# A fused cross-attention and feed-forward kernel: segment and fraction taken from one shifted word, and GpSimd's sums released by their slopes alone

## The chip, the cores and the metric

The kernel runs on one core of a Trainium2 chip. The metric is device time in microseconds (us) of one execution. The core's engines run side by side and meet at semaphores: TensorE (PE) for matrix products, VectorE (DVE), ScalarE (ACT), GpSimd (POOL) for element-wise work, and SyncE (SP), whose queue starts most transfers. A semaphore is a counter: one engine's instruction raises it, another engine's instruction waits for a value. Within an engine, instructions run in the order in which they are written.

## What is computed

Inputs are `x` and a context of 64 x 64 tokens with 128 features each. The first half adds multi-head cross-attention of the layer-normed `x` to `x`. The second half, where the change lies, adds a feed-forward layer to the result:

```
h   = layernorm(x) @ w1 + b1            # 128 -> 512
h   = round(h * 256) / 256
y   = interp(h, X, gelu(X))             # X = -4 .. 4 in steps of 1/4, 33 points; exact gelu at the points
y   = h where h > 4, 0 where h < -4
y   = round(y * 256) / 256
out = round((y @ w2 + b2) * 256) / 256
x   = x + out
```

In units of 1/256, a step of 1/4 is 64. So the rounded hidden value is an integer whose upper bits name the segment of the piecewise line and whose low six bits are the place within it: `y = gelu(lo) + (gelu(lo + 1/4) - gelu(lo)) * fraction / 64`.

## The kernel before, in words

The 4,096 tokens lie in 32 tiles of 128. The attention half goes through them two tiles at a time, in steps. The feed-forward half goes through eight **groups** of four tiles (512 tokens). The 512 hidden features of a group are split into two **units** of 256, unit 0 and unit 1; a unit is a tile of 128 partitions x 1,024 elements. The order on each engine is written out by hand, as loops over groups in the block of that engine; there is no scheduler.

For one unit, the stages are these (names as in the code):

- TensorE multiplies into PSUM (`hidden`, L1193); ScalarE adds a large constant, so that the float `hz` holds the rounded integer in its low mantissa bits (`round_hidden`, L603).
- VectorE takes two bitwise ANDs from `hz`: the **segment** `seg0` (the low six bits cleared, `f_segment`, L914) and the **fraction** `frac` (only the low six bits, `f_fraction`, L920).
- ScalarE looks up gelu at both ends of the segment: `gelu_low` (L611) into `g_lo`, one of three buffers in SBUF, and `gelu_high` (L619) into `g_hi`, two banks of PSUM that all units share.
- VectorE forms the **rise** `g_hi - g_lo` (`f_rise`, L927) and the **slope** product `g_hi * frac / 64` into `y_raw` (`f_slope`, L935). Both read one operand from PSUM and one from SBUF.
- GpSimd adds `g_lo` to `y_raw`: the **sum** (`f_interpolate`, L476). The sum of the very last unit is made by VectorE (L998).
- VectorE rounds (`f_round`, L941) into `act_q`, TensorE multiplies by `w2` (`down`, L1208), ScalarE rounds (L624), and VectorE adds to `x` once per group (`f_out`, L947).

VectorE interleaves units. In `group(gr)` (L949) it runs, in this order: rise and slope of unit 0; round of unit 1 of the group before; segment and fraction of unit 0 of the next group; rise and slope of unit 1; `f_out` of the group before; round of unit 0; segment and fraction of unit 1 of the next group. In groups 1 and 2, two small layer-norm instructions (L723) stand between segment and fraction.

GpSimd's sum waits for its slope and, besides, for a later instruction of VectorE: the fraction of the same unit of the next group (`frac_ready`, L473), and in the last group a round (L475). It doesn't use that instruction's result.

Of the kernel before, what the change touches and what calls it, by code (L numbers as in the profile page):

```python
# [67 lines left out]
FIX = 256.0  # L68


ROUND = 12582912.0
SEG = 64


def xattn_ffn(nc, x_d, ctx_d, wq_d, bq_d, wkv_d, bkv_d, gq_d, gk_d, w1_d, b1_d, w2_d, b2_d, out_d):
# [19 lines left out]
    with ctx:  # L95
        def sb(name, shape, dt=F32):
            return ctx.enter_context(nc.sbuf_tensor(name, shape, dt))
# [9 lines left out]
        rms_eps = sb("rms_eps", [P, 1])  # L107
        round_c = sb("round_c", [P, 1])
        round_out = sb("round_out", [P, 1])
        gelu_lo = sb("gelu_lo", [P, 1])  # L110
        gelu_hi = sb("gelu_hi", [P, 1])
        wq_raw = sb("wq_raw", [P, DIM])
        wq_c = sb("wq_c", [P, DIM])
        wkv_raw = sb("wkv_raw", [P, 2, DIM])
# [79 lines left out]

        x2T = [sb(f"x2T{k}", [P, GTOK]) for k in range(2)]
        hz = [sb(f"hz{u}", [P, UW]) for u in range(UNITS)]
        seg0 = [sb(f"seg0{u}", [P, UW]) for u in range(UNITS)]
        frac = [sb(f"frac{u}", [P, UW], I32) for u in range(UNITS)]
        g_lo = [sb(f"g_lo{k}", [P, UW]) for k in range(3)]
        y_raw = [sb(f"y_raw{u}", [P, UW]) for u in range(UNITS)]  # L200
        act_q = [sb(f"act_q{u}", [P, UW // GTOK, GTOK]) for u in range(UNITS)]
# [7 lines left out]
        g_hi = banks_p[:, 512:1536]  # L209
# [4 lines left out]
        def bank_s(i):  # L214
# [18 lines left out]
            seg_ready frac_ready glo_ready ghi_ready rise_ready slope_done gelu0_done gelu1_done actq0_ready actq1_ready
# [22 lines left out]
        def guarded(eng, tile_stages, before=None):  # L256

            eng.wait_ge(S["bound_sq_ready"], 1)
            bits = eng.value_load(bound_sq[0:1, 0:1].bitcast(I32))
            with eng.If(bits > SAFE_BITS):  # L260
                if before is not None:
                    before()
                with eng.Fori(0, TILES) as t:
                    tile_stages(t)
                eng.wait_ge(S["g_done"], TILES + 1)

        def tok(step_or_group, tile, tiles_per):

            return bass.ds((step_or_group * tiles_per + tile) * P, P)
# [74 lines left out]
        def _(pool):  # L344
            g = nc.gpsimd
            g.memset(ident[:], 0.0).then_inc(S["identity_set"], 1)
            pool.wait_ge(S["identity_set"], 1)
            g.affine_select(out=ident[:], in_=ident[:], compare_op=ALU.not_equal, fill=1.0, base=0,
                            pattern=[[-1, P]], channel_multiplier=1).then_inc(S["identity_ready"], 1)
# [25 lines left out]
            def norms(i):  # L375
# [92 lines left out]
            def f_interpolate(gr, u):  # L468

                n = UNITS * gr + u  # L470
                wait(pool, "slope_done", n + 1)
                if gr + 1 < GROUPS:
                    wait(pool, "frac_ready", n + UNITS + 1)  # L473
                else:
                    wait(pool, "actq1_ready", gr)  # L475
                g.tensor_tensor(y_raw[u][:], g_lo[n % 3][:], y_raw[u][:], ALU.add).then_inc(S[f"gelu{u}_done"], 1)  # L476

            step(STEPS + 1)
# [9 lines left out]
        def _(act):  # L488
            a = nc.scalar
# [108 lines left out]
            def round_hidden(gr, u):  # L598

                n = UNITS * gr + u  # L600
                wait(act, "h_proj", n + 1)
                wait(act, "frac_ready", n - 1)
                a.activation(hz[u][:], banks_s[u][:], ACT.Identity, bias=round_c[:]).then_inc(S["hz_ready"], 1)  # L603

            def gelu_low(gr, u):

                n = UNITS * gr + u
                wait(act, "seg_ready", n + 1)
                if n >= 3:
                    wait(act, f"gelu{(n - 3) % 2}_done", (n - 3) // 2 + 1)  # L610
                a.activation(g_lo[n % 3][:], seg0[u][:], ACT.Gelu, bias=gelu_lo[:], scale=1.0 / FIX).then_inc(S["glo_ready"], 1)  # L611

            def gelu_high(gr, u):

                n = UNITS * gr + u
                wait(act, "slope_done", n)
                if n == 0:
                    act.wait_ge(S["hz_first"], 2)
                a.activation(g_hi, seg0[u][:], ACT.Gelu, bias=gelu_hi[:], scale=1.0 / FIX).then_inc(S["ghi_ready"], 1)  # L619

            def round_out_ff(gr):

# [49 lines left out]
        def _(dve):  # L672
            v = nc.vector
            for dst, value in ((rms_eps, RMS_EPS), (round_c, ROUND), (round_out, ROUND / FIX),
                               (gelu_lo, -ROUND / FIX), (gelu_hi, (SEG - ROUND) / FIX)):
                v.memset(dst[:], value).then_inc(S["setup_dve"], 1)
            v.memset(one_row[:], 1.0).then_inc(S["one_set"], 1)
            for ones in (xn[:, :, DIM - 1], xn_guard[:, :, DIM - 1], xn2_all[:].rearrange("p (t d) -> p t d", d=DIM)[:, :, DIM - 1]):
# [223 lines left out]
            def round_first(u):  # L902

                dve.wait_ge(S["h_proj"], u + 1)
                v.tensor_scalar(hz[u][:], g_hi, ROUND, None, ALU.add).then_inc(S["hz_first"], 1)

            def f_segment(gr, u):

                n = UNITS * gr + u
                dve.wait_ge(S["hz_first"], min(n + 1, UNITS))  # L910
                wait(dve, "hz_ready", n + 1 - UNITS)
                wait(dve, "ghi_ready", n - 1)
                wait(dve, "glo_ready", n - 1)
                v.tensor_scalar(seg0[u][:].bitcast(I32), hz[u][:].bitcast(I32), -SEG, None, ALU.bitwise_and).then_inc(S["seg_ready"], 1)  # L914

            def f_fraction(gr, u):

                n = UNITS * gr + u
                wait(dve, "slope_done", n - 1)
                v.tensor_scalar(frac[u][:], hz[u][:].bitcast(I32), SEG - 1, None, ALU.bitwise_and).then_inc(S["frac_ready"], 1)  # L920

            def f_rise(gr, u):

# [5 lines left out]
            def f_slope(gr, u):  # L929

                n = UNITS * gr + u
                wait(dve, "rise_ready", n + 1)
                wait(dve, "frac_ready", n + 1)
                wait(dve, f"actq{u}_ready", gr)
                v.scalar_tensor_tensor(y_raw[u][:], g_hi, 1.0 / SEG, frac[u][:], ALU.mult, ALU.mult).then_inc(S["slope_done"], 1)  # L935

            def f_round(gr, u):

# [36 lines left out]
            f_segment(0, 0)  # L975
            f_fraction(0, 0)
# [336 lines left out]
```

## Time and profile before

| | |
|---|---|
| median of 3 runs (lowest to highest) | 206.3 us (206.11 to 209.85) |
| the profiled execution, and its span | 205.79 us, 204.0 us |
| busy in the span: PE, DVE, ACT, POOL | 164.8, 170.0, 134.3, 107.4 us |

The span runs from the first instruction to the last; the profiled execution's own time is 1.79 us longer. All rows come from this execution, with times in us from the start of the span. The attention half ends and the feed-forward half begins between about 105 and 123 us; from 152.8 to 189.8 us there are four groups that repeat alike, and from 189.8 us on the last group and the end. A timeline's row gives an instruction's start and length; the next instruction of the engine can start a little before the length shown is over.

### The profile page before, as it was taken

The page shows a single profiled execution, that of the slowest core. Times are in us where ns is not written, and L with a number is a line of the kernel's source. Part 1 is how long each engine was busy: PE and PEld are TensorE (multiplying, and loading weights), DVE is VectorE, ACT ScalarE, POOL GpSimd, SP SyncE. Part 2 cuts the span into 40 slices and gives each one's busy share as a digit, 9 for nine tenths or more (in the row PEclk, how much of TensorE's full clock was granted, in tenths as well). Part 3 has the DMA queues.
Part 4 walks back from the last instruction along what each step waited for, and adds up shares of the span by engine and source line. Part 5 has one row for each costly group of instructions (what it writes and reads, how often), then busy time and mean ns, then how long its engine had stood idle before and what let it go on. Part 6 is the DMA issues. An engine that isn't in the chain of part 4 may idle for free.

```text
span 204.0 us, 7418 instructions
## 1 busy us (share of the span) xinstructions
PE 164.8 (81%) x3011; PEld 125.3 (61%) x3011; DVE 170.0 (83%) x321; ACT 134.3 (66%) x216; POOL 107.4 (53%) x136
## 2 busy tenths in 40 slices
PE   7839569997999999789998598457979898874593
PEld 2618558886877777678866455435656656453593
DVE  5573585678999999888998739979999999999891
ACT  4332364886887677678865868667878888868411
POOL 8172614676776666666743333564445555544530
PEclk9975787999999999999999999999999999999969
DMA  4335175699978976665999000000010101010103
GB/s 102 106 105 103 51 153 102 154 175 186 173 163 100 162 143 139 138 92 106 97 118 106 3 3 2 3 0 29 22 51 2 55 0 51 0 51 0 55 0 103
DMA packets 48694, 16.34 MB, mean 80 GB/s; under 512 B 34994, under 2 KB 48403, under 8 KB 48660
## 3 DMA queue, kind: packets, MB, share of 16 engines
q1 hardware_dynamic: 47956, 15.66, 41.9%
q8 instruction: 24, 0.39, 0.9%
q10 hardware_dynamic: 704, 0.21, 0.4%
q14 instruction: 10, 0.08, 0.2%
HBM read 5.37 MB, written 2.10 MB: 37 GB/s over the span
## 4 chain that ended last, share of the span: by engine, by line
DVE 37%; PE 28%; issue 16%; POOL 10%; DMA 3%; ACT 3%; DVEq 1%; SPq 1%; POOLq 0%; ACTq 0%
POOL y_raw L476 8%; DVE frac L920 5%; DVE xn_all L723 5%; PE banks_p L1115 4%; DVE banks_p L927 4%; DVE v_blk L757 3%; DVE qk_hat L736 3%; PE banks_p L1084 3%; DMA x_all<-in_x_dram 3%; PE banks_p L1070 3%; DVE act_q L941 3%; PE banks_p L1075 3%; DVE y_raw L935 3%; PE banks_p L1080 2%; PE banks_s L1099 2%
## 5 line engine op out<-in xcount | busy, mean ns | idle before, releaser
L476 POOL TENSOR_TENSOR y_raw<-g_lo,y_raw 128x1024 f32<-128x1024 f32 x15 | 35.4, 2360 | 32.2 <-DVE frac L920 31.3
L537 ACT ACTIVATE probs<-banks_s 128x512 f32<-128x512 f32 x64 | 35.7, 598 | 3.8 <-PE banks_s L1099 3.8
L1208 PEld LDWEIGHTS banks_p<-w,act_q 128*128 128x128 f32 x224 | 27.7, 198 | 12.1 <-DVE act_q L941 11.9
L1208 PE MATMUL banks_p<-w,act_q 128*128 128x128 f32 x224 | 29.2, 285 | 6.7 <-DVE act_q L941 6.7
L1193 PE MATMUL banks_s<-x2T,w 128*128 128x512 f32 x56 | 26.6, 596 | 0.8 <-ACT x2T L596 0.8
L611 ACT ACTIVATE g_lo<-seg,gelu_lo 128x1024 f32<-128x1024 f32 x16 | 18.4, 1149 | 8.3 <-DVE seg L914 8.2
L619 ACT ACTIVATE banks_p<-seg,gelu_hi 128x1024 f32<-128x1024 f32 x16 | 17.9, 1118 | 8.3 <-DVE y_raw L935 8.3
L729 DVE TENSOR_REDUCE ms<-qk_sq 128x64 f32<-128x512 f32 x16 | 10.9, 681 | 13.0 <-ACT qk_sq L512 11.7
L1115 PE MATMUL banks_p<-probs,v_blk 128*32 128x64 f32 x1024 | 18.1, 221 | 3.8 <-DVE attn L769 3.0
L362 POOL TENSOR_TENSOR xn<-x_all,stats 128x254 f32<-128x254 f32 x15 | 13.9, 925 | 12.9 <-PE banks_p L1046 7.7
L1115 PEld LDWEIGHTS banks_p<-probs,v_blk 128*32 128x32 f32 x1024 | 15.3, 110 | 8.7 <-issue 6.9
L417 POOL TENSOR_TENSOR parts<-qk_hat,parts 128x512 f16<-128x512 f32 x16 | 18.6, 1161 | 3.3 <-DVE parts L745 3.3
L935 DVE SCALAR_TENSOR_TENSOR y_raw<-banks_p,frac 128x1024 f32<-128x1024 f32 x16 | 19.6, 1225 | 0.5
L927 DVE TENSOR_TENSOR banks_p<-banks_p,g_lo 128x1024 f32<-128x1024 f32 x16 | 19.6, 1226 | 0.4 <-ACT banks_p L619 0.4
L424 POOL TENSOR_TENSOR x_all<-x_all,attn 128x256 f32<-128x256 f32 x16 | 12.5, 781 | 11.7 <-DVE attn L769 11.7
L366 POOL TENSOR_TENSOR xn<-xn,rms_inv 128x254 f32<-128x254 f32 x12 | 7.3, 609 | 18.4 <-ACT rms_inv L527 18.4
L512 ACT ACTIVATE qk_sq<-banks_p 128x512 f32<-128x512 f32 x16 | 9.6, 597 | 11.1 <-PE banks_p L1075 11.1
L1031 PE MATMUL banks_p<-b_parts,pick 128*128 128x256 f16 (+1 forms) x20 | 6.4, 321 | 12.3 <-DVE act_q L941 10.5
L521 ACT ACTIVATE ms_ln<-ms,rms_eps 128x68 f32<-128x68 f32 (+2 forms) x16 | 5.6, 351 | 15.8 <-DVE ms L729 15.8
L757 DVE TENSOR_TENSOR v_blk<-banks_p,bv_rep 64x256 f32<-64x256 f32 x32 | 13.4, 418 | 2.6 <-PE banks_p L1084 2.1
L603 ACT ACTIVATE hz<-banks_s,round_c 128x1024 f32<-128x1024 f32 x14 | 15.3, 1095 | 0.0
L723 DVE TENSOR_SCALAR xn_all<-x_all,stats,rms_inv 128x127 f32<-128x127 f32 x22 | 14.8, 710 | 0.0
(112 smaller groups left out, 360.6 us busy)
## 6 DMA issues: line engine op xcount, KB each, us to landing
x_all<-in_x_dram SPq DMA_DIRECT2D x16, 128.0 KB, 3.4
c_in<-in_ctx_dram SPq DMA_DIRECT2D x16, 128.0 KB, 3.5
out_dram<-x_all SPq DMA_DIRECT2D x7, 256.0 KB, 2.3
partsT<-parts SPq DMA_TRANSPOSE x32, 4.1
w<-in_L_ffn_w_dram SPq DMA_DIRECT2D x2, 256.0 KB, 4.8
w_last<-in_L_ffn_w_dram SPq DMA_DIRECT2D x1, 256.0 KB, 4.5
out_dram<-x_all SPq DMA_DIRECT2D x2, 128.0 KB, 1.9
wkv_raw<-in_L_xattn_Wkv_dram ACTq DMA_DIRECT2D x1, 128.0 KB, 2.9
```

Of the source, the lines that this page charges most:

```text
L417: g.tensor_tensor(low_slot[s % 2], qk_hat[:].rearrange("p w t (h d) -> p w (t h) d", d=DH), high_slots[s % 2][:, :, :, 0, :], ALU.subtract ...
L476: g.tensor_tensor(y_raw[u][:], g_lo[n % 3][:], y_raw[u][:], ALU.add).then_inc(S[f"gelu{u}_done"], 1)
L537: a.activation(probs[s % 2][i][:].rearrange("p t g n -> p (t g n)"), bank_s(i), ACT.Exp).then_inc(S["probs_ready"], 1)
L611: a.activation(g_lo[n % 3][:], seg0[u][:], ACT.Gelu, bias=gelu_lo[:], scale=1.0 / FIX).then_inc(S["glo_ready"], 1)
L619: a.activation(g_hi, seg0[u][:], ACT.Gelu, bias=gelu_hi[:], scale=1.0 / FIX).then_inc(S["ghi_ready"], 1)
L723: v.tensor_scalar(xn2_all[:, tok(s, t, 2)][:, 0:DIM - 1], x_all[:, tok(s, t, 2)][:, 0:DIM - 1], st[:, 2 + t, 1:2], rs[:, 2 + t:3 + t], ALU ...
L757: v.tensor_tensor(v_blk[s % VB][rows, :, :, half, 0:DH], bank_x[rows, 0:4 * 64].rearrange("p (b q d) -> p b q d", b=4, d=DH), bv_rep[rows, ...
L927: v.tensor_tensor(g_hi, g_hi, g_lo[n % 3][:], ALU.subtract).then_inc(S["rise_ready"], 1)
L935: v.scalar_tensor_tensor(y_raw[u][:], g_hi, 1.0 / SEG, frac[u][:], ALU.mult, ALU.mult).then_inc(S["slope_done"], 1)
L1115: last = t_.matmul(bank_o[ROWS * i:ROWS * i + ROWS, c0:c0 + 64], v_blk[s % VB][:, 2 * t + b, 2 * i + gg, :, :].rearrange("p h e -> p (h e) ...
L1193: last = t_.matmul(banks_s[u][:, GTOK * c:GTOK * (c + 1)], w1[:, f0:f0 + P], x2T[gr % 2][:], start=True, stop=True)
L1208: last = t_.matmul(out, act_q[u][:, c, P * t:P * t + P], w2[:, CH // UNITS * u + c, :], start=False, stop=(u == UNITS - 1 and t == GT - 1 ...
```

## The change

Segment and fraction become two halves of one 32-bit word. One VectorE instruction shifts `hz` left by ten bits (`f_split`, L921 of the changed file). Its upper 16 bits, read as a signed integer, are the segment's number; its lower 16 bits, read unsigned, are the fraction times 1,024. ScalarE's two look-ups read the upper halves, and the slope reads the lower halves, each with a stride of two 16-bit elements; their scales and biases change to match. GpSimd's sum waits for its slope alone.

```diff
-        seg0 = [sb(f"seg0{u}", [P, UW]) for u in range(UNITS)]
-        frac = [sb(f"frac{u}", [P, UW], I32) for u in range(UNITS)]
+        split = [sb(f"split{u}", [P, UW], I32) for u in range(UNITS)]
...
+        def segment(u):
+
+            return split[u][:].bitcast(I16).rearrange("p (n w) -> p n w", w=2)[:, :, 1]
+
+        def fraction(u):
+
+            return split[u][:].bitcast(U16).rearrange("p (n w) -> p n w", w=2)[:, :, 0]
...
                 n = UNITS * gr + u
                 wait(pool, "slope_done", n + 1)
-                if gr + 1 < GROUPS:
-                    wait(pool, "frac_ready", n + UNITS + 1)
-                else:
-                    wait(pool, "actq1_ready", gr)
                 g.tensor_tensor(y_raw[u][:], g_lo[n % 3][:], y_raw[u][:], ALU.add).then_inc(S[f"gelu{u}_done"], 1)
...
-                a.activation(g_lo[n % 3][:], seg0[u][:], ACT.Gelu, bias=gelu_lo[:], scale=1.0 / FIX).then_inc(S["glo_ready"], 1)
+                a.activation(g_lo[n % 3][:], segment(u), ACT.Gelu, bias=gelu_low_at[:], scale=SEG / FIX).then_inc(S["glo_ready"], 1)
...
-                v.tensor_scalar(seg0[u][:].bitcast(I32), hz[u][:].bitcast(I32), -SEG, None, ALU.bitwise_and).then_inc(S["seg_ready"], 1)
-
-            def f_fraction(gr, u):
-
-                n = UNITS * gr + u
                 wait(dve, "slope_done", n - 1)
-                v.tensor_scalar(frac[u][:], hz[u][:].bitcast(I32), SEG - 1, None, ALU.bitwise_and).then_inc(S["frac_ready"], 1)
+                v.tensor_scalar(split[u][:], hz[u][:].bitcast(I32), SHIFT, None, ALU.logical_shift_left).then_inc(S["split_ready"], 1)
...
-                v.scalar_tensor_tensor(y_raw[u][:], g_hi, 1.0 / SEG, frac[u][:], ALU.mult, ALU.mult).then_inc(S["slope_done"], 1)
+                v.scalar_tensor_tensor(y_raw[u][:], g_hi, 1.0 / (SEG << SHIFT), fraction(u), ALU.mult, ALU.mult).then_inc(S["slope_done"], 1)
```

On VectorE, one repeating group of the feed-forward half stands like this before, from the round of unit 1 of the group before to the last fraction (`gelu0_done` and `gelu1_done` are raised by GpSimd's sums):

```order
L941 TENSOR_SCALAR act_q<-y_raw 128x1024 [waits ff_proj,gelu1_done]
L914 TENSOR_SCALAR seg<-hz 128x1024 [waits ghi_ready,glo_ready,hz_ready,hz_first]
L920 TENSOR_SCALAR frac<-hz 128x1024 [waits slope_done]
L927 TENSOR_TENSOR banks_p<-banks_p,g_lo 128x1024 [waits glo_ready,ghi_ready]
L935 SCALAR_TENSOR_TENSOR y_raw<-banks_p,frac 128x1024 [waits actq1_ready,frac_ready,rise_ready]
L947 SCALAR_TENSOR_TENSOR x_all<-banks_p,x_all 128x512 [waits ffr_ready]
L941 TENSOR_SCALAR act_q<-y_raw 128x1024 [waits actq0_used,gelu0_done]
L914 TENSOR_SCALAR seg<-hz 128x1024 [waits ghi_ready,glo_ready,hz_ready,hz_first]
L920 TENSOR_SCALAR frac<-hz 128x1024 [waits slope_done]
```

and like this with the change:

```order
L942 TENSOR_SCALAR act_q<-y_raw 128x1024 [waits ff_proj,gelu1_done]
L921 TENSOR_SCALAR split<-hz 128x1024 [waits glo_ready,ghi_ready,slope_done,hz_ready,hz_first]
L928 TENSOR_TENSOR banks_p<-banks_p,g_lo 128x1024 [waits glo_ready,ghi_ready]
L936 SCALAR_TENSOR_TENSOR y_raw<-banks_p,split 128x1024 [waits actq1_ready,split_ready,rise_ready]
L948 SCALAR_TENSOR_TENSOR x_all<-banks_p,x_all 128x512 [waits ffr_ready]
L942 TENSOR_SCALAR act_q<-y_raw 128x1024 [waits actq0_used,gelu0_done]
L921 TENSOR_SCALAR split<-hz 128x1024 [waits glo_ready,ghi_ready,slope_done,hz_ready,hz_first]
```

Each pair of ANDs has become one shift at the place of the first; nothing else on VectorE moved.

On GpSimd, the sums of the last three groups (from unit 1 of group 5 on) stand like this before:

```order
L476 TENSOR_TENSOR y_raw1<-g_lo2,y_raw1 128x1024 [waits frac_ready,slope_done]
L476 TENSOR_TENSOR y_raw0<-g_lo0,y_raw0 128x1024 [waits frac_ready,slope_done]
L476 TENSOR_TENSOR y_raw1<-g_lo1,y_raw1 128x1024 [waits frac_ready,slope_done]
L476 TENSOR_TENSOR y_raw0<-g_lo2,y_raw0 128x1024 [waits actq1_ready,slope_done]
L95 UNCONDITIONAL_BRANCH
```

and like this with the change:

```order
L482 TENSOR_TENSOR y_raw1<-g_lo2,y_raw1 128x1024 [waits slope_done]
L482 TENSOR_TENSOR y_raw0<-g_lo0,y_raw0 128x1024 [waits slope_done]
L482 TENSOR_TENSOR y_raw1<-g_lo1,y_raw1 128x1024 [waits slope_done]
L482 TENSOR_TENSOR y_raw0<-g_lo2,y_raw0 128x1024 [waits slope_done]
L98 UNCONDITIONAL_BRANCH
```

The sums stand in the same order; the second semaphore is gone from each of the fifteen.

## Rows read from the trace of the kernel before

**Rows 1.** Windows: us, busy us by engine (instructions), granted clock, DMA share, GB/s.

```profile
152.80:189.80 37.00, 29.78 (x171) 20.58 (x169) 36.15 (x46) 29.84 (x32) 18.91 (x8) 1.00 0.10 29
189.80:204.00 14.20, 8.72 (x61) 8.02 (x59) 9.55 (x14) 3.32 (x5) 4.70 (x2) 0.88 0.14 41
```

**Rows 2.** Timeline, VectorE and GpSimd, one group: start, length, engine, line, operation [idle before].

```profile
156.65 0.69 DVE L920 TENSOR_SCALAR frac<-hz 128x1024 int32<-128x1024 int32 x1
157.25 1.23 DVE L927 TENSOR_TENSOR banks_p<-banks_p,g_lo 128x1024 f32<-128x1024 f32 x1
157.48 2.37 POOL L476 TENSOR_TENSOR y_raw<-g_lo,y_raw 128x1024 f32<-128x1024 f32 x1 [2.08 <-DVE frac L920]
158.51 1.23 DVE L935 SCALAR_TENSOR_TENSOR y_raw<-banks_p,frac 128x1024 f32<-128x1024 f32 x1
159.65 0.68 DVE L947 SCALAR_TENSOR_TENSOR x_all<-banks_p,x_all 128x512 f32<-128x512 f32 x1
160.25 0.68 DVE L941 TENSOR_SCALAR act_q<-y_raw 128x1024 f32<-128x1024 f32 x1
160.84 0.69 DVE L914 TENSOR_SCALAR seg<-hz 128x1024 int32<-128x1024 int32 x1
161.45 0.69 DVE L920 TENSOR_SCALAR frac<-hz 128x1024 int32<-128x1024 int32 x1
162.05 1.23 DVE L927 TENSOR_TENSOR banks_p<-banks_p,g_lo 128x1024 f32<-128x1024 f32 x1
...
171.29 1.23 DVE L927 TENSOR_TENSOR banks_p<-banks_p,g_lo 128x1024 f32<-128x1024 f32 x1
```

**Rows 3.** Chain of waits in the same group: start, length, what held the end.

```profile
158.51 1.03 DVE y_raw L935
160.25 0.68 DVE act_q L941
...
162.28 2.37 POOL y_raw L476
```

**Rows 4.** Waits from 152.8 to 189.8: waiter, awaited, us in total, times, longest.

```profile
POOL y_raw L476 <- DVE frac L920: 18.1, 8, 2.4
```

**Rows 5.** Timeline, VectorE and GpSimd, 129.7 to 132.2.

```profile
129.74 0.68 DVE L941 TENSOR_SCALAR act_q<-y_raw 128x1024 f32<-128x1024 f32 x1
129.91 1.10 POOL L424 TENSOR_TENSOR x_all<-x_all,attn 128x256 f32<-128x256 f32 x1 [0.77 <-DVE attn L769]
130.34 1.22 DVE L914 TENSOR_SCALAR seg<-hz 128x1024 int32<-128x1024 int32 x1
131.48 0.68 DVE L920 TENSOR_SCALAR frac<-hz 128x1024 int32<-128x1024 int32 x1
```

**Rows 6.** Timeline, GpSimd and VectorE, 47.7 to 49.2.

```profile
47.70 1.15 POOL L417 TENSOR_TENSOR parts<-qk_hat,parts 128x512 f16<-128x512 f32 x1
47.71 1.50 DVE L723 TENSOR_SCALAR xn_all<-x_all,stats,rms_inv 128x127 f32<-128x127 f32 x2
```

**Rows 7.** By line: shortest/median/longest ns, first and last start, forms.

```profile
L424 POOL TENSOR_TENSOR x_all<-x_all,attn x16: 722/736/1110, 40.5 to 129.9; 128x256 f32<-128x256 f32 x16
L723 DVE TENSOR_SCALAR xn_all<-x_all,stats,rstd x10: 329/341/346, 110.5 to 147.1; 128x127 f32<-128x127 f32 x10
L905 DVE TENSOR_SCALAR hz<-banks_p x2: 1206/1208/1209, 107.2 to 113.0; 128x1024 f32<-128x1024 f32 x2
L745 DVE CAST parts<-qk_hat x16: 693/733/1075, 14.1 to 104.5; 128x1024 f16<-128x1024 f32 x16
```

**Rows 8.** Timeline, GpSimd, the power of the variance, twice.

```profile
109.44 1.03 POOL L393 TENSOR_TENSOR rstd<-var_eps,minus_half 128x2 f32<-128x2 f32 x1
...
113.48 0.70 POOL L393 TENSOR_TENSOR rstd<-var_eps,minus_half 128x2 f32<-128x2 f32 x1
```

**Rows 9.** Timeline, TensorE, sixteen products of one unit, twice.

```profile
189.02 1.95 PE L1208 MATMUL banks_p<-w,act_q 128*128 128x128 f32 x16
193.14 3.25 PE L1208 MATMUL banks_p<-w,act_q 128*128 128x128 f32 x16 [2.17 <-DVE act_q L941]
```

More of the change, by code:

```diff
@@ L36 @@
 I32 = mybir.dt.int32
+I16 = mybir.dt.int16
+U16 = mybir.dt.uint16
 ALU = mybir.AluOpType
@@ L72 @@
 SEG = 64
+SHIFT = 10
 def xattn_ffn(nc, x_d, ctx_d, wq_d, bq_d, wkv_d, bkv_d, gq_d, gk_d, w1_d, b1_d, w2_d, b2_d, out_d):
@@ L109, in xattn_ffn @@
         round_out = sb("round_out", [P, 1])
-        gelu_lo = sb("gelu_lo", [P, 1])
-        gelu_hi = sb("gelu_hi", [P, 1])
+        gelu_low_at = sb("gelu_low_at", [P, 1])
+        gelu_high_at = sb("gelu_high_at", [P, 1])
         wq_raw = sb("wq_raw", [P, DIM])
@@ L232, in xattn_ffn @@
             ln2_stats xn2_ready x2_t x2_t_copied hz_first h_proj hz_ready
[L233 removed]
+            split_ready glo_ready ghi_ready rise_ready slope_done gelu0_done gelu1_done actq0_ready actq1_ready
             actq0_used ff_proj ffr_ready y_ready y_stored tail_sum tail_act tail_proj tail_rounded tail_ready""".split()
@@ L601, in round_hidden @@
                 wait(act, "h_proj", n + 1)
-                wait(act, "frac_ready", n - 1)
+                wait(act, "split_ready", n - 1)
                 a.activation(hz[u][:], banks_s[u][:], ACT.Identity, bias=round_c[:]).then_inc(S["hz_ready"], 1)
@@ L607, in gelu_low @@
                 n = UNITS * gr + u
-                wait(act, "seg_ready", n + 1)
+                wait(act, "split_ready", n + 1)
                 if n >= 3:
                     wait(act, f"gelu{(n - 3) % 2}_done", (n - 3) // 2 + 1)
-                a.activation(g_lo[n % 3][:], seg0[u][:], ACT.Gelu, bias=gelu_lo[:], scale=1.0 / FIX).then_inc(S["glo_ready"], 1)
+                a.activation(g_lo[n % 3][:], segment(u), ACT.Gelu, bias=gelu_low_at[:], scale=SEG / FIX).then_inc(S["glo_ready"], 1)
             def gelu_high(gr, u):
@@ L618, in gelu_high @@
                     act.wait_ge(S["hz_first"], 2)
-                a.activation(g_hi, seg0[u][:], ACT.Gelu, bias=gelu_hi[:], scale=1.0 / FIX).then_inc(S["ghi_ready"], 1)
+                a.activation(g_hi, segment(u), ACT.Gelu, bias=gelu_high_at[:], scale=SEG / FIX).then_inc(S["ghi_ready"], 1)
             def round_out_ff(gr):
@@ L674, in _ @@
             for dst, value in ((rms_eps, RMS_EPS), (round_c, ROUND), (round_out, ROUND / FIX),
-                               (gelu_lo, -ROUND / FIX), (gelu_hi, (SEG - ROUND) / FIX)):
+                               (gelu_low_at, 0.0), (gelu_high_at, SEG / FIX)):
                 v.memset(dst[:], value).then_inc(S["setup_dve"], 1)
@@ L905, in round_first, with f_split @@
                 v.tensor_scalar(hz[u][:], g_hi, ROUND, None, ALU.add).then_inc(S["hz_first"], 1)
-            def f_segment(gr, u):
+            def f_split(gr, u):
                 n = UNITS * gr + u
@@ L932, in f_slope @@
                 wait(dve, "rise_ready", n + 1)
-                wait(dve, "frac_ready", n + 1)
+                wait(dve, "split_ready", n + 1)
                 wait(dve, f"actq{u}_ready", gr)
-                v.scalar_tensor_tensor(y_raw[u][:], g_hi, 1.0 / SEG, frac[u][:], ALU.mult, ALU.mult).then_inc(S["slope_done"], 1)
+                v.scalar_tensor_tensor(y_raw[u][:], g_hi, 1.0 / (SEG << SHIFT), fraction(u), ALU.mult, ALU.mult).then_inc(S["slope_done"], 1)
             def f_round(gr, u):
@@ L954, in group @@
                 if gr + 1 < GROUPS:
-                    f_segment(gr + 1, 0)
+                    f_split(gr + 1, 0)
                     if 1 <= gr <= 2:
                         norm_x2(STEPS - 3 + gr)
-                    f_fraction(gr + 1, 0)
                 f_rise(gr, 1)
@@ L966, in group @@
                 if gr + 1 < GROUPS:
-                    f_segment(gr + 1, 1)
-                    f_fraction(gr + 1, 1)
+                    f_split(gr + 1, 1)
                 if gr == 0:
@@ L974, in _ @@
             ln2_statistics(STEPS - 5)
-            f_segment(0, 0)
-            f_fraction(0, 0)
+            f_split(0, 0)
             norm_x2(STEPS - 5)
@@ L980, in _ @@
             round_first(1)
-            f_segment(0, 1)
-            f_fraction(0, 1)
+            f_split(0, 1)
             norm_x2(STEPS - 4)
```

## The prediction

> **What bounds the kernel now.** I read the feed-forward half, the only part that the change touches. First come the windows [rows 1]: over four repeating groups of 37.00 us VectorE is busy for 36.15, TensorE for 29.78, ScalarE for 29.84, GpSimd for 18.91. VectorE sets the pace there. The timeline of one group [rows 2] gives that pace: unit 1's rise starts at 157.25, unit 0's at 162.05, and unit 0's of the group after at 171.29, so a group takes 171.29 - 162.05 = 9.24 us, all of it VectorE instructions back to back. The chain of waits [rows 3] goes through the slope, the round and then GpSimd's sum, which lasts 2.37 and is over as the next round begins. The waits [rows 4] show GpSimd idle for 18.1 us before eight sums, each time for a fraction. The timeline shows what this wait does: the sum of 157.48 runs beside the rise of 157.25 and the slope of 158.51, which have one operand in PSUM, and of the two keep their 1.23 each; it is over when the round of 160.25 comes. No sum stands beside a round, a segment or a fraction.
>
> What happens where they do meet is seen earlier in the program, in two places. At 47.70 [rows 6] a GpSimd instruction of 1.15 us and VectorE's first of two L723, an instruction with all operands in SBUF, start together: the pair takes 1.50 where one alone takes 0.34 [rows 7], so the first stood until GpSimd was done. And at 129.74 [rows 5] a round starts; GpSimd's residual add starts at 129.91, takes 1.10 where its median is 0.74 [rows 7], and is over at 131.01; it really began at 131.01 - 0.74 = 130.27, 0.53 after the round did. The segment that follows the round at 130.34 takes 1.22 in place of 0.69 and is over 0.55 after GpSimd. So each holds the other up for its whole length, and a waiting GpSimd instruction goes ahead of VectorE's next.
>
> **What the change removes.** The ANDs become one shift per unit. Instructions of this kind follow each other 0.60 to 0.61 apart (160.84, 161.45, 162.05 in [rows 2]), so 2 x 0.60 per group go from VectorE. No shift stands in the trace. The nearest row below is the AND, same operand shapes and places: 0.69; I take it. The end above is one element at a time, as from PSUM, 1.21 L905 in [rows 7]. The Trainium skill (VectorE: DVE Perf Modes, "What auto-detection actually checks") says that the faster mode is chosen by where the operands lie and by their shapes, not by the operation; by that the shift takes the AND's price; no run here shows it yet.
>
> Reading 16-bit halves: no row reads such a stride. The nearest is a cast that writes 16-bit parts from 32-bit values, 0.69 to a median of 0.73 L745 in [rows 7] against 0.69 for the AND, so I take nothing, with ends of nothing and 0.05 per slope (16 of them, 0.8 us at most). The slope has an operand in PSUM, which leaves no reason for a gain. ScalarE's look-ups have the same ends, off the path: ScalarE is busy for 29.84 / 4 = 7.46 of a group.
>
> **What it moves: the sums.** Without the second wait, a sum starts right behind its slope, where VectorE's next instructions are those with all operands in SBUF. I write out a repeating group with the durations of [rows 2] and these distances, also from there: an independent instruction starts 0.09 before the end of the one ahead (slope's end 159.74, next at 159.65), the slope 0.03 behind its rise, a sum 0.14 behind the instruction it waits for (157.34 to 157.48). Counting from the start of unit 0's slope:
>
> Slope 0.00 to 1.23. Round of unit 1 from 1.14. The sum of unit 0 is issued at 1.37, but the round is ahead; by [rows 5] it gets going 0.53 after the round's start, at 1.67, and lasts 2.36 to 4.03. The split is issued at 1.74, stands until 4.03 and ends 0.55 later, at 4.58. Rise of unit 1 from 4.49 to 5.72, slope from 5.75 to 6.98; nothing is in their way. The sum of unit 1 goes at 7.12, to 9.48. `f_out` may start at 6.89; one operand is in PSUM, so it runs beside the sum. The round of unit 0 is issued at 7.5 to 8.1, stands until 9.48, ends at 10.03. Split of unit 1 from 9.94, rise from 10.54, next slope at 11.80.
>
> A group takes 11.80 in place of 9.24: 1.20 are saved, and two stalls, of 2.3 behind the first sum and of some 1.5 to 2.0 behind the second, come in; +2.56. Others keep pace: `f_out` hangs on the products after the first round (1.83 + 2.05), and on ScalarE, which looks up behind the split (4.62 to 5.77), rounds a unit (1.09) and then `f_out`'s input (0.65), about 7.5; the round behind it stands until 9.48 anyway. TensorE has 29.78 / 4 = 7.45 of work per group.
>
> **The sum.** Between unit 0's rise of group 1 (132.4) and that of group 7 (189.8) lie six such intervals; groups 1 and 2 hold two L723 more, before as after. 6 x 2.56 = 15.4. In group 0 a fraction goes from VectorE's path without a sum coming in its way, the one at 131.48 [rows 5]: -0.60 (unit 0's fraction of that group gives nothing, since the rise behind it then waits for ScalarE). At the head, the first fraction held up GpSimd's power of the variance: 1.03 at 109.44, 0.70 at 113.48 [rows 8], -0.33, say -0.35; a table load and the last probabilities on ScalarE take the rest. The ends there are 0 and -0.9. In the last group nothing is split, and its sum follows a round as before: 0. So 15.4 - 0.60 - 0.35 = +14.4, and 205.79 + 14.4 = 220.2. The profiled execution lies 0.5 below the median of the runs, 206.3. I predict **220**, and 217 to 224 for this case.
>
> **The rivals.**
> 1. The two don't hold each other up at this place, and a sum runs freely beside round and split. Then VectorE needs 9.24 - 1.20 = 8.04 per group, TensorE's 7.45 and ScalarE's 7.46 fit beside it: 6 x -1.2 - 0.95 = -8.2, 198. Against it speak [rows 5] and [rows 6]; for it only that no row has just this pair. It decides from the point at which a group takes less than 9.24, that is, where the two stalls together stay under 1.20. Chance 0.07. The Trainium skill (SBUF — State Buffer, "Who interferes with whom") calls the port pair that the two engines share an exclusive lock, held for a whole instruction; by that this rival cannot occur.
> 2. VectorE keeps its turn: the split goes directly behind the round, and the sum only then, at 1.74 + 0.53 = 2.27, to 4.63. It runs beside rise (2.34) and slope (3.60 to 4.83) and costs nothing; the second sum still holds the round, from 4.97 to 7.33; the next slope is at 9.65. 6 x 0.41 - 0.95 = +1.5: 207, no change. For it: the split is issued with no wait of its own. Against it: at 130.34 [rows 5] a segment in just that place came second, though in one instance. Chance 0.09. That skill section also says that the order of issue decides; the sum is issued at 1.37, the split at 1.74, and by that the sum goes first.
> 3. The shift takes 1.21 and doesn't meet GpSimd: split from 1.74 to 2.95, rise, slope 4.13 to 5.36, second sum 5.50 to 7.86, round 8.41, split 9.53, next slope 10.71. 6 x 1.47 - 0.35 = +8.5: 214. For it: no row has a shift. Chance 0.05.
> 4. TensorE's clock falls. It was granted 1.00 in the repeating groups and 0.88 in the last stretch [rows 1], where sixteen products took 3.25 behind an idle stretch of 2.17 in place of 1.95 [rows 9]. With 11.80 a group, TensorE waits longer. If 1.3 came onto the path in each of six groups, +7.8 more: 228. Against it: 4.3 of a group are then free on TensorE. Chance 0.07.
>
> **How the numbers follow.** The forecast has 0.72, the rivals 0.07, 0.09, 0.05 and 0.07. The range of 212 to 227 takes in the forecast with the ends of its unknown costs, rival 3 and the smaller outcomes of rival 4; it leaves out rivals 1 and 2, 0.16, and the rest of 4. About 2% (4 us) is what a measurement of this kernel can tell from no change: faster is below 202, slower above 210. Faster is rival 1, not quite all of it, 0.06; within is rival 2, 0.09; slower is the rest, 0.85.
>
> **What would show it.** In the changed profile, in the repeating groups: unit 0's rises 11.8 apart; half of the splits, those of unit 0, at 2.8 and those of unit 1 at 0.69; half of the rounds at 1.9 to 2.5; half of the sums at 2.7, since they are issued while a round runs, and half at 2.37; VectorE shown busy throughout though much of it stands. Rises 8 apart and rounds of 0.69 beside a sum would mean rival 1; 9.7 apart with all splits short, rival 2; splits at 1.2, rival 3; a granted clock well under 1.00 with rises over 12 apart, rival 4. A slope longer than 1.28 would show that the 16-bit operand is not free.

## The result, and the profile after

The changed kernel took 220.81 us in the median of 4 runs (218.5 to 222.0), against 207.76 for the kernel before (206.11 to 209.85, 4 runs). The ratio is 1.067, with a 95% interval of 1.050 to 1.084: slower. (Ratios here leave out runs more than 1.5% above the fastest of their kernel, so where runs spread widely they can differ from the quotient of the medians.) The profiled execution took 218.5 us with a span of 216.7; 12.7 us of span were added.

In the profile after, one repeating group looks like this (timeline, VectorE and GpSimd, from one rise of unit 0 to the next; L928 is the rise, L936 the slope, L942 the round, L921 the split, L948 `f_out`, L482 the sum):

```profile
167.50 1.22 DVE L928 TENSOR_TENSOR banks_p<-banks_p,g_lo 128x1024 f32<-128x1024 f32 x1
168.76 1.23 DVE L936 SCALAR_TENSOR_TENSOR y_raw<-banks_p,split 128x1024 f32<-128x1024 f32 x1
169.90 0.68 DVE L942 TENSOR_SCALAR act_q<-y_raw 128x1024 f32<-128x1024 f32 x1
170.06 2.73 POOL L482 TENSOR_TENSOR y_raw<-g_lo,y_raw 128x1024 f32<-128x1024 f32 x1 [3.63 <-DVE y_raw L936]
170.50 2.84 DVE L921 TENSOR_SCALAR split<-hz 128x1024 int32<-128x1024 int32 x1
173.27 1.22 DVE L928 TENSOR_TENSOR banks_p<-banks_p,g_lo 128x1024 f32<-128x1024 f32 x1
174.52 1.22 DVE L936 SCALAR_TENSOR_TENSOR y_raw<-banks_p,split 128x1024 f32<-128x1024 f32 x1
175.82 2.35 POOL L482 TENSOR_TENSOR y_raw<-g_lo,y_raw 128x1024 f32<-128x1024 f32 x1 [3.03 <-DVE y_raw L936]
176.11 0.69 DVE L948 SCALAR_TENSOR_TENSOR x_all<-banks_p,x_all 128x512 f32<-128x512 f32 x1 [0.37 <-ACT banks_p L630]
176.72 2.00 DVE L942 TENSOR_SCALAR act_q<-y_raw 128x1024 f32<-128x1024 f32 x1
178.65 0.68 DVE L921 TENSOR_SCALAR split<-hz 128x1024 int32<-128x1024 int32 x1
179.25 1.22 DVE L928 TENSOR_TENSOR banks_p<-banks_p,g_lo 128x1024 f32<-128x1024 f32 x1
```

The rises of unit 0 stand at 167.50 and 179.25, 11.75 apart, where they were 9.24 apart before [rows 2]. The work has not grown: rise and slope still take 1.23. Two instructions do the stretching. The split of 170.50 takes 2.84, and it ends 0.55 after the sum of 170.06, which ends at 172.79. The round of 176.72 takes 2.00 and ends 0.55 after the sum of 175.82, at 178.17. The other split and the other round take 0.68. The first sum shows 2.73 where the second has 2.35: it was issued while the round of 169.90 ran, and had to wait for it. Before, the sum of 157.48 lay beside a rise and a slope, and held nothing up [rows 2].

In the chain of waits, the two stretched instructions now stand where the sum stood before [rows 3]:

```profile
170.50 2.85 DVE split L921
...
176.72 2.00 DVE act_q L942
```

GpSimd no longer waits for a fraction [rows 4] but for the slope, as the change says, and it waits longer, because slopes come less often. ScalarE's look-ups wait 17.8 for splits in the same eight units (waits from 155.8 to 202.7; waiter, awaited, us in total, times, longest):

```profile
POOL y_raw L482 <- DVE y_raw L936: 26.6, 8, 3.6
ACT g_lo L617 <- DVE split L921: 17.8, 8, 2.5
```

The windows show the trap in reading such a profile by busy time (us, busy us by engine, granted clock, DMA share, GB/s; first four groups, then two of them apart, then the end):

```profile
155.76:202.72 46.96, 31.88 (x169) 23.95 (x168) 45.22 (x37) 29.15 (x31) 20.31 (x8) 0.91 0.08 23
167.50:179.25 11.75, 9.39 (x48) 7.19 (x47) 11.31 (x11) 7.38 (x8) 5.08 (x2) 0.88 0.08 24
179.25:190.99 11.74, 7.38 (x43) 5.12 (x43) 11.31 (x11) 7.38 (x8) 5.08 (x2) 1.00 0.08 22
202.72:216.70 13.98, 10.30 (x67) 9.81 (x65) 9.43 (x14) 3.82 (x5) 2.74 (x1) 0.81 0.14 39
```

VectorE is "busy" for 45.22 of 46.96 us, nearly as full as before [rows 1], although it has two instructions fewer per group. An instruction that stands still for the other engine counts as busy; only its length, against that of its short twin, tells.

What the change's own parts cost (shortest, median and longest ns by line; first and last start; forms):

```profile
L921 DVE TENSOR_SCALAR split<-hz x16: 669/688/2857, 106.2 to 202.1; 128x1024 int32<-128x1024 int32 x16
L936 DVE SCALAR_TENSOR_TENSOR y_raw<-banks_p,split x16: 1224/1225/1226, 120.9 to 207.7; 128x1024 f32<-128x1024 f32 x16
L617 ACT ACTIVATE g_lo<-split,gelu_low_at x16: 1137/1148/1151, 114.3 to 202.8; 128x1024 f32<-128x1024 int16 x16
L625 ACT ACTIVATE banks_p<-split,gelu_high_at x16: 1108/1118/1119, 115.8 to 205.2; 128x1024 f32<-128x1024 int16 x16
```

A split that nobody holds takes 0.69 like the AND it replaces. The slope with a 16-bit operand takes 1.22 to 1.23, and the look-ups take what they took, 1.15 and 1.12.

### The profile page after: what moved, and what is told of

The parts are those of the page before. It is cut to its first block, busy times and chain, and to the rows that moved or that the text cites. A ratio compares the mean times of both kernels' runs of the same rounds, so it can differ in the third digit from the quotient of the medians.

```text
span 216.7 us, 7387 instructions
## 1 busy us (share of the span) xinstructions
PE 171.4 (79%) x3011; PEld 133.0 (61%) x3011; DVE 184.6 (85%) x305; ACT 133.2 (61%) x216; POOL 109.3 (50%) x136
## 4 chain that ended last, share of the span: by engine, by line
DVE 37%; issue 22%; PE 21%; ACT 6%; POOL 5%; DMA 5%; SPq 2%; DVEq 1%; POOLq 0%; ACTq 0%
DVE act_q L942 7%; DVE split L921 6%; DVE banks_p L928 6%; DVE xn_all L729 3%; PE banks_p L1112 3%; DVE v_blk L763 3%; PE banks_p L1081 3%; PE banks_p L1067 3%; DVE qk_hat L742 3%; DMA x_all<-in_x_dram 2%; PE banks_p L1072 2%; DVE y_raw L936 2%; DMA partsT<-parts 2%; PE banks_s L1096 2%; PE banks_p L1077 2%
## 5 line engine op out<-in xcount | busy, mean ns | idle before, releaser
L482 POOL TENSOR_TENSOR y_raw<-g_lo,y_raw 128x1024 f32<-128x1024 f32 x15 | 37.5, 2502 | 43.5 <-DVE y_raw L936 43.5
L1205 PEld LDWEIGHTS banks_p<-w,act_q 128*128 128x128 f32 x224 | 35.3, 243 | 5.7 <-DVE act_q L942 3.9
L617 ACT ACTIVATE g_lo<-split,gelu_low_at 128x1024 f32<-128x1024 int16 x16 | 18.4, 1148 | 31.1 <-DVE split L921 31.1
L1205 PE MATMUL banks_p<-w,act_q 128*128 128x128 f32 x224 | 35.5, 328 | 2.1 <-DVE act_q L942 2.1
L921 DVE TENSOR_SCALAR split<-hz 128x1024 int32<-128x1024 int32 x16 | 24.4, 1527 | 0.2
L942 DVE TENSOR_SCALAR act_q<-y_raw 128x1024 f32<-128x1024 f32 x15 | 21.2, 1413 | 1.0 <-POOL y_raw L482 1.0
L1028 PEld LDWEIGHTS banks_p<-b_parts,pick 128*128 128x128 f16 x20 | 1.9, 96 | 29.8 <-issue 22.1
L936 DVE SCALAR_TENSOR_TENSOR y_raw<-banks_p,split 128x1024 f32<-128x1024 f32 x16 | 19.6, 1225 | 0.5
L928 DVE TENSOR_TENSOR banks_p<-banks_p,g_lo 128x1024 f32<-128x1024 f32 x16 | 19.5, 1220 | 0.6 <-ACT banks_p L625 0.6
L1112 PE MATMUL banks_p<-probs,v_blk 128*32 128x64 f32 x1024 | 17.9, 221 | 2.6 <-DVE attn L775 1.9
L372 POOL TENSOR_TENSOR xn<-x_all,stats 128x254 f32<-128x254 f32 x15 | 13.2, 882 | 13.2 <-PE banks_p L1043 8.8
L1112 PEld LDWEIGHTS banks_p<-probs,v_blk 128*32 128x32 f32 x1024 | 15.2, 110 | 7.3 <-ACT probs L543 3.9
L625 ACT ACTIVATE banks_p<-split,gelu_high_at 128x1024 f32<-128x1024 int16 x16 | 17.9, 1117 | 2.4 <-DVE y_raw L936 2.3
```

Source lines behind the costliest of these rows:

```text
L617: a.activation(g_lo[n % 3][:], segment(u), ACT.Gelu, bias=gelu_low_at[:], scale=SEG / FIX).then_inc(S["glo_ready"], 1)
L625: a.activation(g_hi, segment(u), ACT.Gelu, bias=gelu_high_at[:], scale=SEG / FIX).then_inc(S["ghi_ready"], 1)
L921: v.tensor_scalar(split[u][:], hz[u][:].bitcast(I32), SHIFT, None, ALU.logical_shift_left).then_inc(S["split_ready"], 1)
L928: v.tensor_tensor(g_hi, g_hi, g_lo[n % 3][:], ALU.subtract).then_inc(S["rise_ready"], 1)
L936: v.scalar_tensor_tensor(y_raw[u][:], g_hi, 1.0 / (SEG << SHIFT), fraction(u), ALU.mult, ALU.mult).then_inc(S["slope_done"], 1)
L942: v.tensor_scalar(act_q[u][:].rearrange("p c n -> p (c n)"), y_raw[u][:], ROUND / FIX, ROUND / FIX, ALU.add, ALU.subtract).then_inc(S[f"ac ...
```

## The experiments

Three theories were to be told apart. **A**: an instruction of VectorE with all operands in SBUF (a split, an AND or a round, 0.69 for 1,024 columns) and a GpSimd sum do not run side by side: one stands until the other is over, so the freed sums stop splits and rounds. **B**: the shift or its 16-bit halves are what is slow. **C**: the two engines share a port's speed and slow each other while they overlap. In all that follows, "groups" are the distances between unit 0's rises in the four repeating groups of the profiled execution.

**The shift with the wait kept.** The changed kernel, with GpSimd's second wait put back:

```diff
                 wait(pool, "slope_done", n + 1)
+                if gr + 1 < GROUPS:
+                    wait(pool, "split_ready", n + UNITS + 1)
+                else:
+                    wait(pool, "actq1_ready", gr)
```

> The shifted word stays; GpSimd's sum waits again for a later VectorE instruction (the split of the same unit of the next group; in the last group the round). Theory A (the two engines hold each other up): sums run beside rise and slope again, so splits and rounds are all near 0.69. Written out like the prediction's group: slope 0.00, round 1.14, split 1.74, rise 2.35, slope 3.61, f_out about 5.2 (it waits for ScalarE), round 5.8, split 6.4, rise 7.0, next slope 8.3, plus some 0.2 where the round waits for its sum: unit 0's rises 8.3 to 8.6 apart, and 199 to 202 us, faster than both. Theory B (the shift or the 16-bit halves are what became slow, not the early sum): the splits stay at 2.8, groups near 11.7, 218 to 222 us.

Measured: 200.82 us in the median of 12 runs (199.23 to 204.53), groups of 8.51. The timeline of VectorE and GpSimd, round to `f_out`:

```profile
161.76 0.69 DVE L946 TENSOR_SCALAR act_q<-y_raw 128x1024 f32<-128x1024 f32 x1 [0.15 <-POOL y_raw L486]
162.37 0.68 DVE L925 TENSOR_SCALAR split<-hz 128x1024 int32<-128x1024 int32 x1
162.97 1.22 DVE L932 TENSOR_TENSOR banks_p<-banks_p,g_lo 128x1024 f32<-128x1024 f32 x1
163.20 2.36 POOL L486 TENSOR_TENSOR y_raw<-g_lo,y_raw 128x1024 f32<-128x1024 f32 x1 [1.47 <-DVE split L925]
164.23 1.22 DVE L940 SCALAR_TENSOR_TENSOR y_raw<-banks_p,split 128x1024 f32<-128x1024 f32 x1
165.82 0.69 DVE L952 SCALAR_TENSOR_TENSOR x_all<-banks_p,x_all 128x512 f32<-128x512 f32 x1 [0.37 <-ACT banks_p L634]
```

The split behind the round takes 0.68, and the sum lies beside rise and slope as before the change. Against the kernel before on that chip the median is lower by 4.6 us (205.38, 17 runs), while the ratio is 0.995 (0.986 to 1.003), unclear: the 17 runs of the kernel before spread from 200.73 to 209.10, and the ratio rests on the two lowest of them. The kernel was run again below for that reason. For the cause it decides at once: the shift alone is not slow, and B falls.

Not every group gains by it. Group 1 takes 11.50 and group 2 takes 10.62, where they took 10.61 and 9.76 before. In these two groups a pair of small layer-norm instructions stood between segment and fraction, ahead of the sum (this row is from the kernel before):

```profile
137.12 0.60 DVE L723 TENSOR_SCALAR xn_all<-x_all,stats,rstd 128x127 f32<-128x127 f32 x2
```

Now it stands behind the split, and the split lets the sum go:

```profile
133.20 2.67 DVE L733 TENSOR_SCALAR xn_all<-x_all,stats,rstd 128x127 f32<-128x127 f32 x2
133.43 2.36 POOL L486 TENSOR_TENSOR y_raw<-g_lo,y_raw 128x1024 f32<-128x1024 f32 x1 [1.48 <-DVE split L925]
```

So a third kind of instruction with all operands in SBUF stands beside a sum, as A has it, and the wait as it is kept here doesn't protect these two groups.

**Two ANDs without the wait.** The other part alone: the kernel before, without GpSimd's second wait.

```diff
                 wait(pool, "slope_done", n + 1)
-                if gr + 1 < GROUPS:
-                    wait(pool, "frac_ready", n + UNITS + 1)
-                else:
-                    wait(pool, "actq1_ready", gr)
```

> The kernel before with its two ANDs, and only GpSimd's second wait taken away. Theory A: slope 0.00, round 1.14, sum 1.67 to 4.03, segment stands until 4.58, fraction 5.2, rise 5.1, slope 6.35, second sum 7.7 to 10.1, round stands until 10.6, segment and fraction to 11.8, next slope 13.0: unit 0's rises 13.0 apart, segments of unit 0 at 2.8, 228 to 232 us, slower than the change. Theory B: no shift, so nothing is slow: groups of 9.2, 204 to 208 us.

Measured: 228.05 us in the median of 4 runs (225.83 to 231.31), ratio 1.125 (1.090 to 1.159), groups of 12.93 where 13.0 was expected. The timeline shows the same two places as with the change (L910 is the segment, L937 the round, L472 the sum):

```profile
163.17 2.73 POOL L472 TENSOR_TENSOR y_raw<-g_lo,y_raw 128x1024 f32<-128x1024 f32 x1 [4.24 <-DVE y_raw L931]
163.61 2.84 DVE L910 TENSOR_SCALAR seg<-hz 128x1024 int32<-128x1024 int32 x1
...
169.53 2.35 POOL L472 TENSOR_TENSOR y_raw<-g_lo,y_raw 128x1024 f32<-128x1024 f32 x1 [3.63 <-DVE y_raw L931]
169.97 2.46 DVE L937 TENSOR_SCALAR act_q<-y_raw 128x1024 f32<-128x1024 f32 x1
```

So the whole loss hangs on the early sums, with or without a shift: 12.93 - 9.24 = 3.69 per group without it. With the shift it is 11.74 - 8.51 = 3.23 against the shift with the wait kept.

**Half sums.** The changed kernel, with the sum over 512 of 1,024 columns; the other half of the sum is left out:

```diff
-                g.tensor_tensor(y_raw[u][:], g_lo[n % 3][:], y_raw[u][:], ALU.add)
+                half = slice(0, UW // 2)
+                g.tensor_tensor(y_raw[u][:, half], g_lo[n % 3][:, half], y_raw[u][:, half], ALU.add)
```

> The changed kernel, but GpSimd adds only the first 512 of 1,024 columns of a unit (the other half of the sum is left out). Theory A: the stalls shrink with the length of the sum, 2.36 to about 1.2: sum 1.67 to 2.85, split ends 3.4, rise 3.3, slope 4.6, second sum 5.9 to 7.1, round 7.7, split 8.3, next slope 9.4: groups of 9.2 to 9.6, splits of unit 0 near 1.7, rounds of unit 0 near 0.8. Theory C (the engines share a port's speed, each slowed while they overlap, rather than one standing still): a split and a round would still be stretched by about the same factor, with splits and rounds at intermediate lengths on both units. Theory B: no change against 11.7.

Measured: 201.65 us in one run, groups of 9.58. The timeline of the two places (L943 the round, L922 the split, L483 the sum):

```profile
159.56 0.68 DVE L943 TENSOR_SCALAR act_q<-y_raw 128x1024 f32<-128x1024 f32 x1
159.73 1.65 POOL L483 TENSOR_TENSOR y_raw<-g_lo,y_raw 128x512 f32<-128x512 f32 x1 [3.63 <-DVE y_raw L937]
160.16 1.76 DVE L922 TENSOR_SCALAR split<-hz 128x1024 int32<-128x1024 int32 x1
...
164.41 1.27 POOL L483 TENSOR_TENSOR y_raw<-g_lo,y_raw 128x512 f32<-128x512 f32 x1 [3.03 <-DVE y_raw L937]
165.31 0.92 DVE L943 TENSOR_SCALAR act_q<-y_raw 128x1024 f32<-128x1024 f32 x1
```

A sum alone takes 1.27 (A had 1.2), the split of unit 0 takes 1.76 (1.7 expected) and the round of unit 0 takes 0.92 (0.8). The split is over 0.54 after its sum's end (161.38 to 161.92), as in the full kernel, where it is 0.55: the split's end follows the sum's end at the same distance, whether the sum is long or short. Against C speaks the other side. The round of 159.56 takes 0.68 though a sum is issued beside it, so it isn't slowed. That sum shows 1.65, 0.38 more than the one that finds nothing running (1.27); in the full kernel the two are 2.73 and 2.35, 0.38 apart as well, though the split lies beside the longer sum for 1.1 us more. So a sum waits for the round and is not slowed by the split that stands beside it; with a shared speed it would be. Groups of 9.58 lie at the upper end of what A gave.

**Only unit 1's sums free.** The sum of unit 0 waits for the split behind its slope:

```diff
                 wait(pool, "slope_done", n + 1)
+                if u == 0 and gr + 1 < GROUPS:
+                    wait(pool, "split_ready", n + UNITS + 1)
```

> The changed kernel, but the sum of unit 0 waits for the split that follows its slope; the sum of unit 1 stays free. This is the order of the prediction's second rival made by hand. Theory A: all splits near 0.69 and only the rounds of unit 0 stand (about 2.0 to 2.5): slope 0.00, split 1.74, sum 2.5 to 4.9, slope 3.6, second sum 5.0 to 7.3, round ends 7.9, split 8.5, next slope 9.65: groups of 9.6 to 9.8, 207 to 210 us. Theory B: splits stay at 2.8 and groups at 11.7.

Measured: 208.56 us in the median of 4 runs (207.74 to 210.21), ratio 1.032 (1.016 to 1.049), groups of 9.66 to 9.79. The timeline (L923 the split, L484 the sum, L950 `f_out`, L944 the round):

```profile
168.24 0.69 DVE L923 TENSOR_SCALAR split<-hz 128x1024 int32<-128x1024 int32 x1
169.07 2.37 POOL L484 TENSOR_TENSOR y_raw<-g_lo,y_raw 128x1024 f32<-128x1024 f32 x1 [4.90 <-DVE split L923]
171.61 2.36 POOL L484 TENSOR_TENSOR y_raw<-g_lo,y_raw 128x1024 f32<-128x1024 f32 x1 [0.17 <-DVE y_raw L938]
172.89 0.69 DVE L950 SCALAR_TENSOR_TENSOR x_all<-banks_p,x_all 128x512 f32<-128x512 f32 x1 [1.36 <-ACT banks_p L632]
173.50 1.02 DVE L944 TENSOR_SCALAR act_q<-y_raw 128x1024 f32<-128x1024 f32 x1
```

The time and the groups are as expected, by another path in part. The split is short, and the second sum still holds the round. But in this group `f_out` first waited 1.36 for ScalarE, so the round stood for only the rest of the sum, which ends at 173.97, and shows 1.02, not 2.0 to 2.5. It is like this in two of the four groups, where TensorE's granted clock was 0.83 and 0.82. In the other two it was 0.99 and 1.00; there `f_out` waits 0.17 and the round shows 2.20, as expected. In all four the round ends some 0.55 behind the sum. The prediction's second rival is this order; 9.65 was worked out for it, and the changed kernel with its 11.75 is seen not to take it.

**Four buffers for the shifted word.** This one goes after a step that missed (next section). With four buffers in turn, a split no longer waits for the slope just ahead of it (look-ups and slope then read buffer `n % 4`):

```diff
-        split = [sb(f"split{u}", [P, UW], I32) for u in range(UNITS)]
+        split = [sb(f"split{k}", [P, UW], I32) for k in range(2 * UNITS)]
...
-                wait(dve, "ghi_ready", n - 1)
-                wait(dve, "glo_ready", n - 1)
-                wait(dve, "slope_done", n - 1)
-                v.tensor_scalar(split[u][:], hz[u][:].bitcast(I32), SHIFT, None, ALU.logical_shift_left).then_inc(S["split_ready"], 1)
+                wait(dve, "ghi_ready", n - 3)
+                wait(dve, "glo_ready", n - 3)
+                wait(dve, "slope_done", n - 3)
+                v.tensor_scalar(split[n % 4][:], hz[u][:].bitcast(I32), SHIFT, None, ALU.logical_shift_left).then_inc(S["split_ready"], 1)
```

> The changed kernel with four buffers for the shifted word in place of two, so that a split need not wait for the slope just ahead of it; the sums stay free. It tests why group 0 took 10.6 us (unit 0's rise to the next) where 8.9 was forecast. Theory A: in group 0 the split stands directly behind its slope and waited for it, so the freed sum was issued first and held it for 2.3. Without that wait the split is issued 0.09 before the slope's end, ahead of the sum: a split of 0.69 there and group 0 at 8.7 to 9.1. The repeating groups stay at 11.7 to 11.8, since a round stands between slope and split there; in all 1 to 2.5 us less than the change. Rival: the split of group 0 waits for ScalarE's rounding of its input, and then it stays at 2.8 and group 0 at 10.6.

Measured: 216.29 us in the median of 4 runs (214.15 to 217.47), groups of 11.74, and group 0 at 8.88 where the changed kernel has 10.59. The profiled execution took 216.8, 1.7 less than that of the changed kernel (218.5), which is what group 0 gives; the medians of the two were not measured side by side. In the changed kernel, group 0 shows slope, sum, split and rise like this:

```profile
120.86 1.22 DVE L936 SCALAR_TENSOR_TENSOR y_raw<-banks_p,split 128x1024 f32<-128x1024 f32 x1
122.16 2.36 POOL L482 TENSOR_TENSOR y_raw<-g_lo,y_raw 128x1024 f32<-128x1024 f32 x1 [1.90 <-DVE y_raw L936]
122.22 2.86 DVE L921 TENSOR_SCALAR split<-hz 128x1024 int32<-128x1024 int32 x1
124.99 1.22 DVE L928 TENSOR_TENSOR banks_p<-banks_p,g_lo 128x1024 f32<-128x1024 f32 x1
```

and with four buffers like this:

```profile
120.89 1.22 DVE L936 SCALAR_TENSOR_TENSOR y_raw<-banks_p,split 128x1024 f32<-128x1024 f32 x1
122.03 0.68 DVE L921 TENSOR_SCALAR split<-hz 128x1024 int32<-128x1024 int32 x1
122.19 2.75 POOL L482 TENSOR_TENSOR y_raw<-g_lo,y_raw 128x1024 f32<-128x1024 f32 x1 [1.90 <-DVE y_raw L936]
123.30 1.23 DVE L928 TENSOR_TENSOR banks_p<-banks_p,g_lo 128x1024 f32<-128x1024 f32 x1 [0.59 <-ACT banks_p L625]
```

The slope of 120.86 ends at 122.08. With two buffers the split waits for that end and is issued at 122.22, 0.06 behind the sum, and it stands for 2.2. With four it is issued at 122.03, ahead of the sum, and takes 0.68; the sum waits 0.4 instead. Six hundredths of a microsecond of issue order decide over 1.7.

**`f_out` behind the round.** With the wait kept, `f_out` stood 0.37 for ScalarE in each group (165.82 above). Here it changes places with the round of unit 0:

```diff
+                f_round(gr, 0)
                 if 1 <= gr < GROUPS - 1:
                     f_out(gr - 1)
-                f_round(gr, 0)
```

> The shifted word with the second wait kept, and besides VectorE's f_out of the group before stands behind the round of unit 0 in place of ahead of it. With the wait kept, f_out stood 0.37 per group for ScalarE. Theory A: the round fills that gap and then itself waits some 0.2 for its sum: groups of 8.2 to 8.4 in place of 8.5, 1 to 2 us less than with the wait alone. Rival: TensorE's bias, which waits for f_out, gets later and holds the round of the next group up: groups of 8.5 or more.

Beside it, the shift with the wait kept and nothing moved:

> The shifted word with the second wait kept, the same kernel as before, run beside the reordered one on one chip: groups of 8.5 again, 199 to 202 us, and below the kernel before by 3 to 6 us in the medians.

Measured on one chip, beside 11 runs of the kernel before (205.31, 201.94 to 207.53): 199.38 us with `f_out` moved (6 runs, 198.82 to 204.48; ratio 0.975, 0.967 to 0.983) and 199.98 with the wait alone (6 runs, 198.84 to 201.98; ratio 0.982, 0.974 to 0.990). Groups are 8.28 and 8.51. The three instructions at the changed place (L946 round, L952 `f_out`, L925 split):

```profile
165.33 0.69 DVE L946 TENSOR_SCALAR act_q<-y_raw 128x1024 f32<-128x1024 f32 x1
165.94 0.68 DVE L952 SCALAR_TENSOR_TENSOR x_all<-banks_p,x_all 128x512 f32<-128x512 f32 x1
166.54 0.68 DVE L925 TENSOR_SCALAR split<-hz 128x1024 int32<-128x1024 int32 x1
```

They follow each other 0.60 apart; the idle time is gone. 0.23 per group shows in the trace as worked out; in the medians the two versions differ by 0.6, short of the 1 to 2 us that was expected and less than their spread, so only the trace separates them. The shift with the wait kept is well below the changed kernel. Against the kernel before it is 1.8% lower in this ratio, where the first comparison gave 0.5%: a small gain is likely, and it is under the 2% that the prediction took as the least that can be told from no change. The trace shows it in the repeating groups, 8.51 in place of 9.24.

## Why the prediction was right or wrong

**The shift's price and the 16-bit halves**: 0.69 taken, 0.69 measured; nothing taken for the halves, and slope and look-ups are unchanged to the hundredth.

**The stalls**: the written-out group gave 11.80, and the repeating groups took 11.73 to 11.75. Split of unit 0: 2.84 worked out, 2.84 to 2.85 measured. Sums: 2.66 and 2.36 worked out, 2.73 and 2.35 measured. Round of unit 0: 2.0 measured, at the short end of the 1.93 to 2.53 that was worked out, because `f_out` stood for ScalarE until 176.11, 7.35 after the slope's start where about 7.5 was worked out. That GpSimd goes ahead of VectorE's next instruction rested on one instance [rows 5]; here it happens in every group.

**The six intervals**: 15.4 forecast. From unit 0's rise of group 1 (130.19) to that of group 7 (202.72) are now 72.53, before 57.35 (132.43 to 189.78): +15.2. Group 1 got its share, +2.72, in another order than the one written out: GpSimd went straight from the sum that the round of unit 1 waited for, over at 133.66, to the next sum, and that one held the round (2.81), while the split took 0.68.

**Group 0, the step that failed**: "In group 0 a fraction goes from VectorE's path without a sum coming in its way ...: -0.60". Group 0 took 10.59 in place of 9.49, +1.10. No round stands between slope and split there, and the change had joined the fraction's wait for the slope to the split. The wait itself is named in the rows of the change's order; what was missed is that it puts the split behind the sum. The run with four buffers shows this: 8.88 without that wait, 8.87 in the runs with the wait kept.

**The head**: -0.35 forecast. From VectorE's last normalisation of queries and keys (`qk_hat`, L736 at 103.81 before, L742 at 101.26 after) to the first rise: 19.13 before, 18.34 after, -0.79. GpSimd's power of the variance took 0.71 in place of 1.03 [rows 8], as worked out. But the other runs with a shift had 18.2 to 19.8 there, so the size of this term stays open.

**What no term was for**: 2.55 of the profiled difference lie ahead of that normalisation, in the attention half, which the change doesn't touch: 103.81 before, 101.26 after, and between 99.1 and 101.4 in the seven experiments. The last stretch is 0.24 shorter. So -2.55 - 0.79 + 1.10 + 15.2 - 0.24 = +12.7, which is the difference of the spans. The forecast of +14.4 met the medians (+13.1) closely, but in the profiled execution partly by luck: the 1.7 missed in group 0 is set off by 2.55 that the change does not make.

**The rivals**: that the two would not hold each other up (198), and that VectorE would keep its turn (207), did not happen. The groups of 8.04 that the first of them gave are not far from what the shift with its wait kept reaches, 8.51. A slow shift did not happen. TensorE's clock did fall: it was granted 0.88 in the group from 167.5 and 1.00 in the next, and the two took 11.75 and 11.74; in the last of the four it was 0.79, and that group took 11.73. So the fall came and cost nothing in these groups, as the free time on TensorE had suggested.

## What to carry to other kernels

A wait that seems to protect nothing may be there to keep two engines apart; before taking one away, look up which instructions the freed one will lie beside, and whether any pair of that kind has been stretched anywhere in the trace. Here VectorE's instructions with one operand in PSUM (rise, slope, `f_out`) kept their lengths beside a sum, and those with all operands in SBUF (split, segment, round, the layer-norm pair) stood until it was over. So place GpSimd's long instructions beside the former, and look at every group when instructions are merged: the wait that was kept let the sum go too early in groups 1 and 2. And time a group with such a stall by the lengths of single instructions against their shortest twins, since the stalled engine is shown as busy.

## What the runs showed of the hardware that was not expected

A fall of TensorE's granted clock from 1.00 to 0.88 over a group left its length at 11.75, and one to 0.79 at 11.73. The runs of one and the same kernel spread by up to 8.4 us (200.73 to 209.10), far more than the repeating groups, which agree to 0.02. In the profile of the kernel before, TensorE has three waits between 30 and 110 us that nothing in the profile releases (1.1 at L1070, 1.1 at L1084, 0.7 at L1115), 2.9 us in all. In the changed kernel's profile they sum to 1.1, and two of the three are at the same instructions (L1067 and L1112 there). Whether they make part of the 2.55 in the attention half, and why they come, is not shown.
